# First attention: stationary values in column tiles, output made transposed

**Profile.** The page is one execution under the profiler, slowest core; times in us unless marked ns, Lnnn a source line. Parts: engine busy times, 40 slices in busy tenths (PEclk is TensorE's granted clock), DMA queues, the critical chain, the costliest instruction groups (busy, mean ns, idle before and its releaser), DMA issues.

```text
span 3436.4 us, 73856 instructions
## 1 busy us (share of the span) xinstructions
PE 2480.1 (72%) x23784; PEld 2098.6 (61%) x23785; DVE 1563.6 (46%) x4604; ACT 1193.3 (35%) x2315; POOL 957.6 (28%) x1095
## 2 busy tenths in 40 slices
PE   4999995788888459439999999839553325577770
PEld 3888873777778436328888888836332223576660
DVE  2323225676777633463334343343455555222225
ACT  2222221676777323223333333203131222244330
POOL 1101002010010354510000000042217777377772
PEclk9656656899999679759999999959755557899985
DMA  1000000000000212200000000121201133333325
GB/s 71 1 0 0 0 1 21 14 17 13 14 14 16 100 51 63 83 0 1 0 0 0 0 0 0 39 102 42 106 9 47 47 82 86 88 100 98 98 74 220
DMA packets 123044, 147.75 MB, mean 43 GB/s; under 512 B 27199, under 2 KB 103547, under 8 KB 121147
## 3 DMA queue, kind: packets, MB, share of 16 engines
q1 hardware_dynamic: 97779, 98.63, 9.7%
q0 software_dynamic: 25088, 46.59, 4.1%
HBM read 90.24 MB, written 59.36 MB: 44 GB/s over the span
## 4 chain that ended last, share of the span: by engine, by line
PE 54%; issue 14%; DVE 13%; POOL 8%; ACT 4%; DMA 2%; SPq 2%; DVEq 1%; ACTq 0%; POOLq 0%
PE psum L442 5%; PE psum L1406 4%; POOL m_sorted_x L2005 4%; PE psum L1359 3%; PE psum L1334 3%; PE psum L1392 3%; PE psum L2158 3%; PE psum L425 3%; POOL m_y L2028 3%; PE psum L849 2%; PE psum L831 2%; PE psum L2178 2%; PE psum L2152 2%; PE psum L1383 2%; PE psum L409 2%
## 5 line engine op out<-in xcount | busy, mean ns | idle before, releaser
L2005 POOL DMA_INDIRECT m_sorted_x<-scratch x352 | 343.4, 975 | 127.9 <-issue 101.4
L938 ACT ACTIVATE scratch<-psum 128x1024 bf16<-128x1024 f32 x320 | 322.8, 1054 | 27.9 <-PE psum L831 27.3
L2474 DVE COPY scratch<-psum 88x512 f32<-88x512 f32 (+2 forms) x156 | 107.4, 688 | 421.6 <-PE psum L2165 414.2
L2028 POOL DMA_INDIRECT m_y<-xnT,scratch x224 | 220.2, 983 | 226.6 <-ACT xnT L2270 160.7
L831 PE MATMUL psum<-scratch 128*128 128x128 bf16 x2560 | 209.0, 228 | 70.4 <-ACT scratch L938 49.9
L2158 PE MATMUL psum<-scratch,xnT 128*128 x784 | 190.8, 390 | 91.7 <-issue 61.3
L849 PE MATMUL psum<-scratch 128*128 128x32 bf16 x7680 | 245.1, 178 | 0.1
L849 PEld LDWEIGHTS psum<-scratch 128*128 128x128 bf16 x7680 | 230.4, 97 | 0.2 <-ACT scratch L938 0.2
L2028 POOL DMA_INDIRECT m_y<-scratch x200 | 196.6, 983 | 96.1 <-issue 47.3
L250 PE MATMUL psum<-consts,ln_xn 128*128 128x128 f32 x192 | 61.2, 458 | 222.5 <-DVE ln_xn L223 207.3
L831 PEld LDWEIGHTS psum<-scratch 128*128 128x128 bf16 x2560 | 162.7, 101 | 88.6 <-ACT scratch L938 56.0
(11 more groups left out here) (345 smaller groups left out, 5506.6 us busy)
## 6 DMA issues: line engine op xcount, KB each, us to landing
scratch<-m_sorted_x SPq DMA_DIRECT2D x432, 65.0 KB, 1.8
scratch<-m_y SPq DMA_DIRECT2D x16, 1024.0 KB, 6.0
scratch<-in_m_up SPq DMA_DIRECT2D x1, 5808.0 KB
m_sorted_x<-scratch POOLq DMA_INDIRECT x352
m_sorted_x<-in_m_pad SPq DMA_DIRECT2D x83, 65.0 KB, 2.5
scratch<-scratch SPq DMA_DIRECT2D x32, 168.0 KB, 2.5
scratch<-in_ctx SPq DMA_DIRECT2D x2, 2048.0 KB, 11.4
scratch<-m_y SPq DMA_DIRECT2D x16, 256.0 KB, 3.0
```

The lines of the kernel that those rows point to most:

```text
L938: nc.scalar.activation(oh[n % 4], places_at[n % 2], ACT.Relu).then_inc(rla.sem, 1)
L2005: nc.gpsimd.indirect_dma_start(out=sorted_x, out_offset=bass.IndirectOffsetOnAxis(ap=index[i][:, n:n + 1], axis=0), in_=staged[i][:, n * R ...
L2028: nc.gpsimd.indirect_dma_start(out=y_rows, out_offset=bass.IndirectOffsetOnAxis(ap=y_index[q][:, i:i + 1], axis=0), in_=ys[q % RING][:, i ...
L2474: nc.vector.tensor_copy(hTs[u % 2][0:rows], bank[6 + u % 2][0:rows, :]).then_inc(hc.sem, 1)
```

**Starting point.**

| | us |
|---|---|
| median of 3 runs | 3438.11 |
| lowest, highest | 3434.35, 3444.53 |
| the profiled execution | 3438.26 |
| its span in the trace | 3436.4 |
| TensorE busy in the span | 2480.1 (72%) |
| VectorE, ScalarE, GpSimd busy | 1563.6, 1193.3, 957.6 |
| first attention, from its first projection to its last update | about 54.9 to 516.2 |
| mean granted clock over the span | 0.794 |

**Reference program.**

```python
x = x + xattn(layernorm(x), ctx, ctx, w_q, b_q, w_k, b_k, w_v, b_v, w_out, b_out)

def xattn(q, k, v, ...):
    qh, kh, vh = q @ w_q.T + b_q, k @ w_k.T + b_k, v @ w_v.T + b_v   # to (B, S, 16, 8)
    scores = einsum('bqhd,bkhd->bhqk', qh, kh) / sqrt(8)
    attn = softmax(scores, axis=-1)
    out = einsum('bhqk,bkhd->bqhd', attn, vh).reshape(B, S, 128)
    return out @ w_out.T + b_out
```

**Change tried.** The values become the weights and the probabilities stream. For each quad `q` the weights are 32 columns wide and the product lands on partitions 32q to 32q+31, so the output comes out with channels on partitions. Head `r` of each quad has its 8 value columns at place `r` of the 32 and zeros elsewhere, and the four heads accumulate. A second set of 16 products with blocks of ones gives each channel its head's sum. Division is now on 128x128 sums, its result goes straight into the output product, and the transpose, its copy on ScalarE and their waits go. `weigh` runs one step later, in one piece behind `natural`; the probabilities have twice the buffers.

```diff
-    vaug = arena.take(GB * H * (DH + 1)).rearrange("p (b h e) -> p b h e", b=GB, h=H)
+    vm = arena.take(GB * H * 40)
+    ones = arena.take(P)
-    pT = [arena.take(GT) for _ in range(QUADS)]
-    rsum = arena.take(2 * H)
-    ao, aoT = arena.take(2 * P), arena.take(2 * P)
+    pT = [arena.take(GT) for _ in range(2 * QUADS)]
+    rsum = arena.take(P)
+    aoT = arena.take(P)
...
     def pool(p):
-        nc.gpsimd.memset(vaug[:, :, :, DH:DH + 1], 1.0).then_inc(ones_set, 1)
+        nc.gpsimd.memset(vm, 0.0).then_inc(ones_set, 1)
+        nc.gpsimd.memset(ones, 0.0).then_inc(ones_set, 1)
+        p.wait_ge(ones_set, 2)
+        for r in range(4):
+            nc.gpsimd.memset(ones[:, r * 40:r * 40 + DH], 1.0).then_inc(ones_set, 1)
...
         def normalise(g, b, c):
-            v.wait_ge(av.sem, av.at(g, (b + 1) * QUADS))
-            o = bank[6][:, 0:H * (DH + 1)].rearrange("p (h e) -> p h e", h=H)
-            r = rsum[:, b % 2 * H:b % 2 * H + H]
-            c.link(nc.vector.reciprocal(r, o[:, :, DH]))
-            v.wait_ge(aot.sem, aot.at(g, b - 1))
-            nc.vector.tensor_tensor(ao[...], o[:, :, 0:DH], r..., ALU.mult).then_inc(aon.sem, 1)
+            v.wait_ge(av.sem, av.at(g, b + 1))
+            c.link(nc.vector.reciprocal(rsum, bank[6][:, P:2 * P]))
+            v.wait_ge(yd.sem, yd.at(g, b))
+            nc.vector.tensor_tensor(aoT, bank[6][:, 0:P], rsum, ALU.mult).then_inc(aon.sem, 1)
...
         def step(g, b, c):                      # VectorE
             if more(g, b + 1):
-                row_max(g, b + 1, c)
+                row_max(g, b + 1)
+            if b:
+                normalise(g, b - 1, c)
+            if more(g, b + 1):
+                split_max(g, b + 1, c)          # the cast and subtraction that ended row_max
             if b:
                 update(g, b - 1)
-            normalise(g, b, c)
...
-        def weigh(g, b, q):
-            t.wait_ge(ex.sem, ex.at(g, b * QUADS + q + 1))
-            if q == 0:
-                t.wait_ge(aon.sem, aon.at(g, b))
-            for r in range(4):
-                h = q * 4 + r
-                ins = nc.tensor.matmul(bank[6][:, h * (DH + 1):(h + 1) * (DH + 1)], pT[q][:, r * P:(r + 1) * P],
-                                       vaug[:, b % GB, h, :], start=True, stop=True)
-            ins.then_inc(av.sem, 1)
+        def weigh(g, b):
+            t.wait_ge(ex.sem, ex.at(g, (b + 1) * QUADS))
+            t.wait_ge(ones_set, 6)
+            t.wait_ge(aon.sem, aon.at(g, b))
+            t.wait_ge(xd.sem, xd.at(g, b))
+            for part in range(2):
+                for r in range(4):
+                    for q in range(QUADS):
+                        weights = ones[:, r * 32:(r + 1) * 32] if part else \
+                            vm[:, (b % GB * QUADS + q) * 160 + r * 32:(b % GB * QUADS + q) * 160 + (r + 1) * 32]
+                        ins = nc.tensor.matmul(bank[6][rows(q), part * P:(part + 1) * P], weights,
+                                               pT[b % 2 * QUADS + q][:, r * P:(r + 1) * P], start=r == 0, stop=r == 3)
+            ins.then_inc(av.sem, 1)
...
         def step(g, b):                         # TensorE
             t.wait_ge(nmc.sem, nmc.at(g, b + 1))
             turned_scores(g, b, 0)
             if more(g, b + 1):
                 natural(g, b + 1)
+            if b:
+                weigh(g, b - 1)
             if more(g, b + 2):
                 project(g, b + 2)
             turned_scores(g, b, 1)
-            if b:
-                turn_out(g, b - 1)
-            for q in range(2):
-                weigh(g, b, q)
             if more(g, b + 1):
                 turn_max(g, b + 1)
             if b:
                 project_out(g, b - 1)
-            for q in range(2, QUADS):
-                weigh(g, b, q)
...
         def step(g, b):                         # ScalarE
             exps(g, b, 0)
             copy_qkv(g, b + 2)
             exps(g, b, 1)
-            if b:
-                copy_ao(g, b - 1)
             if more(g, b + 1):
                 copy_max(g, b + 1)
```

More of the change, by code:

```diff
@@ L305, in stage_attention0 @@
     ex = core.shared_counter("att_ex", GB * QUADS, G)
-    av = core.shared_counter("att_av", GB * QUADS, G)
+    av = core.shared_counter("att_av", GB, G)
     aon = core.shared_counter("att_aon", GB, G)
-    aot = core.shared_counter("att_aot", GB, G)
-    aoc = core.shared_counter("att_aoc", GB, G)
     yd = core.shared_counter("att_yd", GB, G)
@@ L349, in dve, with row_max @@
             .then_inc(masks_set, 1)
-        def row_max(g, b, c):
+        def row_max(g, b):
             n = nm[:, b % 2 * H:b % 2 * H + H]
@@ L356, in row_max, with split_max @@
                                         X, ALU.max, negate=True).then_inc(mx.sem, 1)
+        def split_max(g, b, c):
+            n = nm[:, b % 2 * H:b % 2 * H + H]
             v.wait_ge(nmt.sem, nmt.at(g, b - 1))
@@ L365, in normalise @@
         def normalise(g, b, c):
-            v.wait_ge(av.sem, av.at(g, (b + 1) * QUADS))
-            o = bank[6][:, 0:H * (DH + 1)].rearrange("p (h e) -> p h e", h=H)
-            r = rsum[:, b % 2 * H:b % 2 * H + H]
-            c.link(nc.vector.reciprocal(r, o[:, :, DH]))
-            v.wait_ge(aot.sem, aot.at(g, b - 1))
-            nc.vector.tensor_tensor(ao[:, b % 2 * P:(b % 2 + 1) * P].rearrange("p (h e) -> p h e", h=H),
-                                    o[:, :, 0:DH], r.unsqueeze(2).to_broadcast([P, H, DH]), ALU.mult) \
-                .then_inc(aon.sem, 1)
+            v.wait_ge(av.sem, av.at(g, b + 1))
+            c.link(nc.vector.reciprocal(rsum, bank[6][:, P:2 * P]))
+            v.wait_ge(yd.sem, yd.at(g, b))
+            nc.vector.tensor_tensor(aoT, bank[6][:, 0:P], rsum, ALU.mult).then_inc(aon.sem, 1)
         def update(g, b):
@@ L377, in update @@
             xs = x[:, ds((g * GB + b) * P, P)]
-            nc.vector.tensor_tensor(xs, xs, bank[1][:, 0:P], ALU.add).then_inc(xd.sem, 1)
+            nc.vector.tensor_tensor(xs, xs, bank[6][:, 2 * P:3 * P], ALU.add).then_inc(xd.sem, 1)
         def step(g, b, c):
             if more(g, b + 1):
-                row_max(g, b + 1, c)
+                row_max(g, b + 1)
[3 more added lines that the diff above has]
+                split_max(g, b + 1, c)
             if b:
                 update(g, b - 1)
-            normalise(g, b, c)
         c = Chain(v, chain, 0)
-        row_max(0, 0, c)
+        row_max(0, 0)
+        split_max(0, 0, c)
         step(0, 0, c)
         run_sequences(v, step, chain, c.n)
+        normalise(G - 1, GB - 1, Chain(v, chain, G - 1, chain.per - 1))
         update(G - 1, GB - 1)
@@ L404, in natural @@
             t.wait_ge(mx.sem, mx.at(g, b * QUADS))
-            t.wait_ge(aoc.sem, aoc.at(g, b - 2))
-            t.wait_ge(xd.sem, xd.at(g, b - 2))
             for r in range(4):
@@ L434, in turned_scores, with project_out @@
                         ins.then_inc(st.sem, 1)
-        def weigh(g, b, q):
-            t.wait_ge(ex.sem, ex.at(g, b * QUADS + q + 1))
-            if q == 0:
-                t.wait_ge(aon.sem, aon.at(g, b))
-            for r in range(4):
-                h = q * 4 + r
-                ins = nc.tensor.matmul(bank[6][:, h * (DH + 1):(h + 1) * (DH + 1)], pT[q][:, r * P:(r + 1) * P],
-                                       vaug[:, b % GB, h, :], start=True, stop=True)
+        def weigh(g, b):
[10 more added lines that the diff above has]
+                                               pT[b % 2 * QUADS + q][:, r * P:(r + 1) * P], start=r == 0, stop=r == 3)
             ins.then_inc(av.sem, 1)
-        def turn_out(g, b):
+        def project_out(g, b):
             t.wait_ge(aon.sem, aon.at(g, b + 1))
[L448 to L458, removed]
+            nc.tensor.matmul(bank[6][:, 2 * P:3 * P], aoT, wo, start=True, stop=False)
+            nc.tensor.matmul(bank[6][:, 2 * P:3 * P], core.ones_row, core.bias["a0_out"], start=False, stop=True) \
                 .then_inc(yd.sem, 1)
@@ L497, in pe @@
         run_sequences(t, step)
-        turn_out(G - 1, GB - 1)
+        weigh(G - 1, GB - 1)
         project_out(G - 1, GB - 1)
@@ L503, in act @@
         a.wait_ge(w_in, 80)
-        a.wait_ge(ones_set, 1)
+        a.wait_ge(ones_set, 6)
         def copy_max(g, b):
@@ L514, in exps @@
             for q in (2 * pair, 2 * pair + 1):
[L515 to L521, removed]
+                a.wait_ge(av.sem, av.at(g, b - 1))
+                nc.scalar.activation(pT[b % 2 * QUADS + q], bank[4 + q % 2], ACT.Exp, scale=SCALE).then_inc(ex.sem, 1)
         def copy_qkv(g, b):
@@ L532, in copy_qkv @@
                 .then_inc(qkv.sem, 1)
-            nc.scalar.activation(vaug[:, b % GB, :, 0:DH], bank[7][:, 3 * P:4 * P].rearrange("p (h e) -> p h e", h=H),
-                                 ACT.Copy).then_inc(qkv.sem, 1)
+            out = vm[:, b % GB * H * 40:(b % GB + 1) * H * 40].rearrange("p (h n) -> p h n", n=40)[:, :, 0:DH]
```

(2 more changed lines are left out.)

**Effect.** Faster: a run takes 5.1% less time than it did.

| | before | after |
|---|---|---|
| median, us | 3436.23 (8 runs) | 3260.32 (8 runs) |
| lowest, highest | 3433.94, 3444.53 | 3251.41, 3267.77 |
| span of the profiled execution | 3436.4 | 3251.2 |
| mean granted clock over the span | 0.794 | 0.831 |
| first attention: first projection to last update | 54.9 to 516.2 | 54.8 to 332.4 |

The ratio is 0.9486, with a 95% interval of 0.9471 to 0.95: 176 us faster by the medians. The time came from the first attention alone. Between the profiled executions it ends 184 us earlier and the whole program 185 us earlier; the later stages take what they took.

The account below looks back on a forecast made before the run. TensorE was taken to bound the first attention; other parts 5.8, weighing 2.2 and waits 1.3 and 0.3 made a 9.6 us step against 13.6, about 128 us over 32 steps, taken as 120: 3318 us, range 3265 to 3425.

Parts of the forecast that it names:

- TensorE bounds the stage at a mixed clock, and dense streaming will bring the clock up: First attention: TensorE busy for all of a 13.6 us step at mean clock 0.62; high level expected for most of it.
- The other parts of TensorE's step shrink from 8.2 to 5.8 us: TensorE's work in a first-attention step apart from weighing: 8.2 us falls to about 5.8 at the high clock.
- Column tiles overlap as the row tiles do, so weighing takes 2.2 us: Product of probabilities and values: 64 instructions of 128 columns in four column tiles, about 2.2 us at the high clock.
- ScalarE's exponentials and copy leave 1.3 us of TensorE uncovered, and the longer reciprocal adds 0.3 us through VectorE: After the second score pair, two exponentials and the maxima's copy expose 1.3 us; a 0.9 us reciprocal adds another 0.3 us.
- The sum: a step of 9.6 us against 13.6: First-attention step: 5.8 + 2.2 + 1.3 + 0.3 = 9.6 us, 4 us saved; about 128 us by 32 steps, 120 taken.
- The strongest way to slower: no overlap of column tiles, 3530 us: Weighing's 64 instructions take some 110 ns each at the high clock, a step near 17 us; slower given 0.10.

**Why the prediction missed its range.**

The change makes the first attention's value product hold the values as weights in four column tiles and stream the probabilities, 128 columns an instruction instead of 9. Forecast were 3318 us, between 3265 and 3425; measured were 3260.32 us, against 3436.23 us before.

**The main cause of the gain is TensorE's clock.** In the old kernel with 128 columns streamed instead of 9, and nothing else edited, the kernel took 3285.87 us, 154.5 us less than the unchanged kernel in the same job (ratio 0.9553, against 0.9486 for the whole change). The granted clock went from 0.62 over a step to 1.00, that is from a mix of 1.2 and 2.4 GHz to 2.4 GHz alone. That run has the same weight loads as before, and at the high level its weighing instructions take 112 ns, as the old ones do with 9 columns where they meet that level; at the low level the old ones take 213 ns. The mirror holds too: with 9 columns streamed, the changed kernel took 3282.43 us (ratio 0.9537), slower than with 128, with a clock of 0.57 to 0.80 over most of the stage, although its weighing was shorter. The Trainium skill, "TensorE: Matmul & The Clock Gate", section "Part 1: The HAM clock gate", describes a block that watches how busy TensorE is and grants one of these two levels; these runs agree, and show that weight loads with 9 columns each do not keep the level up, although the profile counts TensorE as 100% busy.

Step by step:

- *TensorE bounds the stage at a mixed clock, and dense streaming will bring the clock up.* Right, shown as above. The prediction took the high level "for most of the step"; it was granted in full, apart from a few steps in which it dropped (0.97 from 100 to 300 us).
- *The other parts of TensorE's step shrink from 8.2 to 5.8 us.* Right in kind, too little: TensorE is busy for 7.2 us of a step, and without weighing that leaves 5.3 us.
- *Column tiles overlap as the row tiles do, so weighing takes 2.2 us.* Right, and a little better: 64 instructions in 1.9 us, 30 ns each, where 30 instructions in row tiles take 1.08 us at the same clock, 36 ns each. A 128-column instruction alone takes 0.11 us, so all four tiles ran at once. The overlap needs neighbours in different tiles: with all products of one column tile in a row an instruction took 67 ns and the kernel 3327.56 us.
- *ScalarE's exponentials and copy leave 1.3 us of TensorE uncovered, and the longer reciprocal adds 0.3 us through VectorE.* This is the step that failed most: TensorE was idle for 0.8 us of a step, not 1.6. The gap between the last score product of a step and the first of the next is indeed 1.45 us, but TensorE turns the maxima and does the output product in it, 0.7 us of work that the forecast had already counted among the other parts. And the 0.3 us does not come on top, because the waits for ScalarE and for VectorE run side by side: the exponentials and the turned maxima are done within 0.2 us of each other. With GpSimd's product held until VectorE had split the maxima, the loop through VectorE became shorter (its cast fell from 0.89 to 0.18 us) and most steps still took 7.9 to 8.1 us, held by the loop through ScalarE; the kernel took 3252.35 us (ratio 0.9456, an interval that overlaps that of the change).
- *The sum: a step of 9.6 us against 13.6.* The usual step is 8.0 us: 0.8 us less from the waits, 0.5 us from the other parts, 0.3 us from weighing. Those 1.6 us by 32 steps are 51 us, and another 8 us had been taken off the forecast gain at the end; the forecast lay 58 us above the measurement. All three sizes erred to the same side, so the range, which ended at 3265 us, stood too high as a whole. The mechanism was right, and the waits, double their measured size, were half of the error.
- *The strongest way to slower: no overlap of column tiles, 3530 us.* It did not happen. With the products ordered so that one column tile follows itself, part of the overlap went, but the clock stayed up (0.99 from 100 to 300 us), and the kernel was still 3% faster than before. The price had assumed a mix of clock levels. What no overlap at all costs was not run.

What is left of the gain, about 21 us beyond the denser stream, is a usual step of 8.0 us instead of the 9.0 us of the old kernel with 128 columns: weighing 1.9 instead of 3.6 us and no transpose (0.26 us), less the 0.8 us that TensorE now waits. On average it is 8.3 instead of 9.0 us, as the clock still dropped in a few steps of the new kernel.

**What to carry to other kernels.**

When the profile has TensorE 100% busy but its clock between the two levels, look for a stretch in which, as here, wide weight loads meet few streamed columns: exchanging the operands, so that the narrow one is stationary, can pay more through the clock of everything around it than through its own time. Small products in separate row or column tiles should be ordered so that neighbours in the program lie in different tiles. And once TensorE stops being the bound, add waits only along one loop, take the longest loop and not their sum, and subtract the work that TensorE still does inside a gap.

**What the runs showed of the hardware.**

- With 128x128 float32 weights, an instruction took the same time with 9 as with 128 streamed columns at the same clock: 112 ns at the high level (12 in 1.34 us with 9 columns, 16 in 1.79 us with 128). At the low level, with 9 columns, it was 213 ns (10 in 2.13 us). The wider stream cost nothing, and the clock stayed at 1.00 where it had been 0.62 over a step.
- Four column tiles of 32, all on the same 128 rows, overlapped fully in float32: the weight loads of 64 instructions took 1.70 us, 27 ns each, against 0.11 us for one instruction with 128 columns alone. The Trainium skill, "TensorE: Matmul & The Clock Gate", section "Part 3: Packing small matmuls — row/col tiling", has 2.38 times for three column tiles and 512 columns; here it was about 4 for four.
- With four products (eight instructions) in a row in the same column tile, the cost was 67 ns an instruction, between full overlap and none. What limits it there was not tried.
- VectorE's cast from SBUF to SBUF waits for a GpSimd product that is running: 0.89 us beside it, 0.18 us apart from it. The Trainium skill, "SBUF — State Buffer", section "Who interferes with whom", tells of a port pair that GpSimd uses and that VectorE's copies and casts can take too, where the one that comes first keeps it for its whole instruction; the cast here, which began second and ended within 0.1 us of the product, agrees.
